# Layer 1's causal masking shared by VectorE, ScalarE and GpSimd in a two-layer attention and expert kernel

**Profiler page.** The page is one execution under the profiler, slowest core; times in us unless marked ns, Lnnn a source line. Parts: engine busy times, 40 slices in busy tenths (PEclk is TensorE's granted clock), DMA queues, the critical chain, the costliest instruction groups (busy, mean ns, idle before and its releaser), DMA issues.

```text
span 600.9 us, 10396 instructions
## 1 busy us (share of the span) xinstructions
PE 494.6 (82%) x3821; PEld 320.6 (53%) x3821; DVE 342.2 (57%) x921; ACT 216.2 (36%) x301; POOL 243.9 (41%) x292
## 2 busy tenths in 40 slices
PE   1797787999999999989888977947887788787992
PEld 0674432455644654563467845943455566563792
DVE  5654587577487757752236751325596888843131
ACT  1356232654455355538554601202231311110120
POOL 5567366233342433335422665552220220323154
PEclk9998698999999999999999999998998989979997
DMA  8306999663156225405699622312846283111320
GB/s 265 154 19 192 308 276 301 168 200 100 37 143 183 64 61 145 139 16 125 167 159 211 201 91 86 106 37 73 233 159 192 63 220 116 54 36 54 89 63 11
DMA packets 73731, 79.86 MB, mean 133 GB/s; under 512 B 11010, under 2 KB 50563, under 8 KB 73424
## 3 DMA queue, kind: packets, MB, share of 16 engines
q1 hardware_dynamic: 70824, 73.15, 44.0%
q0 software_dynamic: 2560, 5.58, 2.7%
q10 hardware_dynamic: 296, 0.47, 0.2%
HBM read 44.07 MB, written 35.72 MB: 133 GB/s over the span
## 4 chain that ended last, share of the span: by engine, by line
PE 54%; DVE 21%; POOL 7%; issue 5%; DMA 5%; ACT 4%; SPq 2%; POOLq 0%; DVEq 0%; ACTq 0%
PE ps_pair L1525 19%; PE ps_accum L1525 16%; PE ps_max_pair L1525 14%; DVE sb_work L1418 3%; POOL sb_rstd L594 2%; DVE sb_mpart L1178 2%; DVE sb_mpart L1187 2%; DVE sb_stats L1067 2%; POOL xe_scr L614 1%; PE ps_turn L1533 1%; PE ps_max_pair L1533 1%; PE ps_turn L1711 1%; SPq L368 1%; DVE sb_y_tmp L1076 1%; PE ps_turn L1525 1%
## 5 line engine op out<-in xcount | busy, mean ns | idle before, releaser
L1178 DVE TENSOR_REDUCE sb_mpart<-ps_max_pair 128x4 f32<-128x512 f32 x132 | 87.9, 687 | 42.2 <-PE ps_max_pair L1525 41.7
L909 ACT ACTIVATE sb_work<-ps_pair 128x1024 f32<-128x1024 f32 x80 | 80.9, 1025 | 61.1 <-PE ps_pair L1525 60.3
L1525 PE MATMUL ps_max_pair<-sb_ring,sb_m_sets 128*128 128x512 f32 x146 | 63.6, 465 | 6.9 <-DVE sb_mpart L1178 4.7
L671 POOL TENSOR_SCALAR_AFFINE_SELECT sb_work<-sb_work 128x512 f32<-128x512 f32 (+1 forms) x48 | 37.8, 792 | 63.9 <-ACT sb_work L909 63.9
L1525 PE MATMUL ps_pair<-sb_ring,sb_xsets 128*128 128x512 f32 x160 | 56.9, 442 | 2.1 <-ACT sb_work L909 1.3
L1525 PE MATMUL ps_accum<-sb_work,sb_v_aug 128*32 128x128 f32 (+3 forms) x768 | 57.2, 400 | 1.1 <-POOL sb_work L671 1.1
L1525 PE MATMUL ps_pair<-sb_ident_bf,sb_ones_bf 128*128 128x512 bf16 x177 | 45.3, 405 | 14.6 <-DMA sb_x<-y_scr 7.9
L1525 PEld LDWEIGHTS ps_max_pair<-sb_ring,sb_m_sets 128*128 128x128 f32 x146 | 26.3, 190 | 41.7 <-DVE sb_mpart L1178 25.5
L1418 DVE TENSOR_TENSOR sb_work<-ps_pair,sb_cst 128x1024 f32<-128x1024 f32 x32 | 37.5, 1213 | 3.1 <-PE ps_pair L1525 3.1
L1525 PEld LDWEIGHTS ps_pair<-sb_ident_bf,sb_ones_bf 128*128 128x128 bf16 x177 | 17.8, 104 | 35.8 <-DMA sb_x<-y_scr 8.1
L614 POOL DMA_INDIRECT xe_scr<-sb_exit_rows,sb_slot_all x16 | 15.9, 997 | 50.6 <-DVE sb_slot_all L1159 46.9
(11 more groups left out here) (255 smaller groups left out, 994.4 us busy)
## 6 DMA issues: line engine op xcount, KB each, us to landing
sb_ka_stk<-mk_scr SPq DMA_DIRECT2D x16, 512.0 KB
sb_expert_rows<-xe_scr SPq DMA_DIRECT2D x16, 258.0 KB, 2.8
sb_m_sets<-q_scr SPq DMA_DIRECT2D x16, 256.0 KB
xe_scr<-sb_cst SPq DMA_DIRECT2D x4, 1024.0 KB, 14.0
sb_mw<-in_mw SPq DMA_DIRECT2D x16, 256.0 KB, 5.9
sb_xsets<-k_scr SPq DMA_DIRECT2D x15, 256.0 KB
q_scr<-sb_qs SPq DMA_DIRECT2D x12, 256.0 KB, 3.6
k_scr<-sb_ks SPq DMA_DIRECT2D x12, 256.0 KB, 4.0
```

Source lines behind the costliest of these rows:

```text
L671: pool.affine_select(weights, weights, [[0, weights.shape[1]], [0, HL], [1, P]], ALU.is_ge, 0.0, base=0, channel_multiplier=-1).then_inc(s ...
L909: act.activation(unit_slots(i), pair[u % 2][:], ACT.Exp, scale=SCALE).then_inc(s["exp_done"], 1)
L1178: dve.tensor_reduce(mpart[:, m // NPAIR, m % NPAIR, :], max_banks[m % 2][:].rearrange("p (h k) -> p h k", h=HL), AX.X, ALU.max).then_inc(s ...
L1525: return pe.matmul(dst, lhsT, rhs, start=start, stop=stop, skip_group_check=True)
```

**Timings so far.**

| What | Value |
|---|---|
| median of 3 runs | 601.42 us (599.51 to 602.9) |
| profiled execution | 602.63 us, its span 600.9 us |
| TensorE busy, whole span | 494.6 us (82%) |
| VectorE busy, whole span | 342.2 us (57%) |
| ScalarE busy, whole span | 216.2 us (36%) |
| GpSimd busy, whole span | 243.9 us (41%) |
| VectorE's maskings in layer 1, first and last start | 433.7 and 526.2 us |

**Computes.**

```python
qkv = layernorm(x) @ W_attn + b_attn          # split in q, k, v, 16 heads of 8
q, k = elu(q) + 1, elu(k) + 1
# for each token, kv and ksum over all tokens up to and with it:
kv   = kv + k[..., :, None] * v[..., None, :]
ksum = ksum + k
y    = einsum('bhi,bhij->bhj', q, kv) / (einsum('bhi,bhi->bh', q, ksum)[..., None] + 1e-6)
x = x + y @ W_proj + b_proj
# then 0.5 * experts(layernorm(x)): 8 experts, best one of each token, 256 tokens each at most
```

**Modification.** VectorE masks only the first pair of each tile's scores. ScalarE copies the second pair into its slot of `work`, and GpSimd clears the late keys there in place with a select. TensorE's scores wait for the mask or for the copy, its answers for the mask and for the select. The scatters of sequences 0 and 1 are issued in two halves with other GpSimd work between them. Some of the semaphores of the expert choice and placing are merged, at the same places.

```diff
 # GpSimd
+            def clear_late_keys(b, t):
+                g = NT * b + t
+                pool.wait_ge(s["l1_copied"], g + 1)
+                part = work[:, (2 * g + 1) % 4].rearrange("p a (h q) -> p (a h) q", h=HL)
+                pool.affine_select(part, part, [[0, 2 * HL], [1, P]], ALU.is_ge, 0.0,
+                                   base=0, channel_multiplier=-1).then_inc(s["l1_cleared"], 1)
...
+            clear_late_keys(0, 0)
             for b in range(B):
+                clear_late_keys(b, 1)
+                if b >= 2:
+                    scatter(1, b - 2, 2, NT)
                 if b + 2 < B:
                     base(b + 2)
                 if b:
                     rsqrt(norm_of_exit(b - 1), (b - 1) % 2)
+                clear_late_keys(b, 2)
                 if b + 2 < B:
                     low_queries(b + 2)
-                if b:
-                    scatter(1, b - 1)
+                clear_late_keys(b, 3)
+                if b + 1 < B:
+                    clear_late_keys(b + 1, 0)
+                if b:
+                    scatter(1, b - 1, 0, 2 if b + 1 < B else NT)
 # ScalarE
+            def scores_in(b, t):
+                g = NT * b + t
+                act.wait_ge(s["l1_s"], 2 * g + 2)
+                if g >= 2:
+                    act.wait_ge(s["l1_y"], g - 1)
+                act.copy(work[:, (2 * g + 1) % 4], pair[1][:]).then_inc(s["l1_copied"], 1)
...
             def attend(b):
                 enters = b + 2 < B
+                scores_in(b, 1)
                 if b:
                     answers_turned(b - 1)
                 numerators(b, 0)
+                scores_in(b, 2)
...
                     z(b + 2, 1)
+                scores_in(b, 3)
+                if enters:
                     round_queries(b + 2)
...
                     router_exp(B + b - 1)
+                if b + 1 < B:
+                    scores_in(b + 1, 0)
                 numerators(b, 3)
 # VectorE
             def mask(b, t):
-                for pr in range(2):
-                    n = 2 * (NT * b + t) + pr
-                    dve.wait_ge(s["l1_s"], n + 1)
-                    if n >= 4:
-                        dve.wait_ge(s["l1_y"], (n - 4) // 2 + 1)
-                    dve.tensor_tensor(work[:, n % 4].rearrange("p a (h q) -> p (a h) q", h=HL),
-                                      pair[n % 2][:].rearrange("p a (h q) -> p (a h) q", h=HL),
-                                      bc(const("key_upto"), 2 * HL), ALU.mult).then_inc(s["l1_masked"], 1)
+                g = NT * b + t
+                dve.wait_ge(s["l1_s"], 2 * g + 1)
+                if g >= 2:
+                    dve.wait_ge(s["l1_y"], g - 1)
+                dve.tensor_tensor(work[:, 2 * g % 4].rearrange("p a (h q) -> p (a h) q", h=HL),
+                                  pair[0][:].rearrange("p a (h q) -> p (a h) q", h=HL),
+                                  bc(const("key_upto"), 2 * HL), ALU.mult).then_inc(s["l1_masked"], 1)
 # TensorE, scores(b, t) and answers(b, t)
-                        pe.wait_ge(s["l1_masked"], n - 1)
+                        pe.wait_ge((s["l1_masked"], s["l1_copied"])[pr], n // 2)
...
-                pe.wait_ge(s["l1_masked"], 2 * g + 2)
+                pe.wait_ge(s["l1_masked"], g + 1)
+                pe.wait_ge(s["l1_cleared"], g + 1)
```

More of the change, by code:

```diff
@@ L98 @@
 kv_mm kv_evac ym_mm yar_mm yar_evac y_sum proj_mm attn_base attn_x wr_sum wr_mid lg_mm lg_max lg_sub lg_scaled lg_exp
-top_cand top_max top_onehot top_sum top_rcp rank_mm rank_a rank_b rank_c rank_d rank_e rank_f rank_g
+top_cand top_onehot top_sum top_rcp rank_mm rank_a rank_b rank_c rank_d rank_e
 rank_j scattered xg0 xg1 xg2 xg3 xg_t xg_evac h_mm h_relu_a h_relu_v ye_mm ye_evac
 ye_kept0 ye_kept1 spill_in places_in kept0 kept1 kept2 left1 left2 l1_mm l1_z l1_min l1_exp l1_feat l1_hi l1_lo l1_khi l1_klo l1_vaug l1_kt
-l1_ktok l1_qkept l1_kkept l1_stk0 l1_stk1 l1_s l1_masked l1_kv l1_kvev l1_y l1_yev l1_yt l1_den l1_rcp
+l1_ktok l1_qkept l1_kkept l1_stk0 l1_stk1 l1_s l1_masked l1_copied l1_cleared l1_kv l1_kvev l1_y l1_yev l1_yt l1_den l1_rcp
 l1_yn l1_y1t l1_y1ev l1_out l1_base l1_x out_done consts_bf bias_prep""".split()
@@ L1051, in _ @@
                 keys_by_token(b)
+            scores_in(0, 0)
             for b in range(B):
@@ L1117, in choose @@
                                          scalar=0.0, in1=const("down"), op0=ALU.is_ge, op1=ALU.mult).then_inc(s["top_cand"], 1)
-                dve.wait_ge(s["top_cand"], r + 1)
-                dve.tensor_reduce(r1[1][:], r8[2][:], AX.X, ALU.max).then_inc(s["top_max"], 1)
-                dve.wait_ge(s["top_max"], r + 1)
+                dve.wait_ge(s["top_cand"], 2 * r + 1)
+                dve.tensor_reduce(r1[1][:], r8[2][:], AX.X, ALU.max).then_inc(s["top_cand"], 1)
+                dve.wait_ge(s["top_cand"], 2 * r + 2)
                 top = r1[1][:].unsqueeze(2).broadcast_to([P, NT, E])
@@ L1149, in place @@
                 dve.tensor_tensor(r1[7][:], r1[4][:], r1[5][:], ALU.add).then_inc(s["rank_e"], 1)
-                dve.wait_ge(s["rank_e"], 2 * r + 2)
-                dve.tensor_tensor(r1[7][:], r1[7][:], spare[:], ALU.subtract).then_inc(s["rank_f"], 1)
+                dve.wait_ge(s["rank_e"], 4 * r + 2)
+                dve.tensor_tensor(r1[7][:], r1[7][:], spare[:], ALU.subtract).then_inc(s["rank_e"], 1)
                 dve.wait_ge(s["top_rcp"], r + 1)
@@ L1155, in place @@
                                          op0=ALU.mult, op1=ALU.mult)
-                dve.wait_ge(s["rank_f"], r + 1)
-                dve.tensor_tensor(r1[7][:], r1[7][:], r1[6][:], ALU.mult).then_inc(s["rank_g"], 1)
-                dve.wait_ge(s["rank_g"], r + 1)
+                dve.wait_ge(s["rank_e"], 4 * r + 3)
+                dve.tensor_tensor(r1[7][:], r1[7][:], r1[6][:], ALU.mult).then_inc(s["rank_e"], 1)
+                dve.wait_ge(s["rank_e"], 4 * r + 4)
                 dve.tensor_tensor(places, r1[7][:], spare[:], ALU.add).then_inc(s["rank_j"], 1)
```

**Predicted.** Layer 1's attention was taken as bound by VectorE and TensorE in turn. Savings of 1.75 us a sequence, 2 us in the first two, made about 7.5 us, less 0.5: net 7, so 594.5 us, range 589.5 to 600.

**Effect.** Slower: a run takes 0.93% more time than it did.

The changed kernel took 609.45 us (median of 4, 603.1 to 611.89) beside 602.16 us before on the same chip: a ratio of 1.0093, interval 1.0051 to 1.0135. Run a second time, as the last experiment, it gave 1.0086 (1.0055 to 1.0117). It is slower by 0.9%, where 594.5 us, 1.2% faster, was forecast. A ratio compares fast executions alone, leaving out those over 1.5% above the fastest of their kernel, while a median counts all, so the two can differ by some tenths of a per cent.

A forecast was written before the change was run, and what follows sets the result against it.

The forecast's parts named there:

- VectorE is the fuller engine: Layer 1's attention: VectorE busy 81.57 of 97 us; moving 16 of 32 maskings removes about 19.4 us, not all on the path.
- The copy and the select in series, 2.1 us: Layer 1's attention, second pair of scores: about as long as two maskings, so little won where scores arrive last.
- Each sequence saves 1.75 us or more: Layer 1's attention: 1.75 us saved a sequence, 2 us each in the first two, about 7.5 us in all.
- 0.6 us at the scores behind the normalisation of the leaving sequence: First masking pair after the exit norm: halving saves about 1.15 us, counted as 0.6 because the next scores lose overlap.
- 1.15 us at the masking ahead of the placing: Second masking pair, in VectorE's own queue ahead of the placing: halving it saves 1.15 us.
- 0.5 us off, in all, for the reciprocal root: GpSimd's select and half scatter stand ahead of the reciprocal root on the chain: 0.5 us taken off the saving.
- Strongest way to slower: GpSimd's in-order queue delays answers and exit norms, 1 us at ten of 16 tiles: 605 us; slower by over 0.5%, 0.06.
- the forecast of 7 us: Whole kernel: about 7.5 us saved in layer 1's attention less 0.5 us for the root, net 7 us, giving 594.5 us.

The follow-up runs named there:

- the trace of equal clocks: The changed kernel run again unaltered, its last three sequences at the clocks of the kernel before; 608.18 us, ratio 1.0086.

**Why the prediction was wrong.**

The change gave half of VectorE's causal maskings in layer 1's attention to a ScalarE copy and a GpSimd select; 594.5 us was forecast, 7 us less than before, and the kernel took 609.45, beside 602.16. The main cause: at the first tile of layer 1's attention the copy stood behind another copy in ScalarE's queue and the select behind a reciprocal root in GpSimd's. TensorE's first answers started 5.84 us after the first masking instead of 3.07, after 2.15 us of idling, and in the 6 us behind that its clock was 0.54 in one trace and 0.50, the lower of its levels (1.2 GHz), in the other. With only these two instructions moved ahead in their queues, the kernel took 0.9986 of the time before, for 1.0086 and 1.0093 with the change as it was.

- *VectorE is the fuller engine, and half of its maskings go to engines with room: 19.4 us off it.* VectorE's busy time in the whole trace fell from 342.2 to 330.1 us, and to 324.7 us with the selects left out: the selects lengthened VectorE's own work by 5.4 us (by 3.9 us in a second trace, 328.6). That these engines had room was true of their mean, 22% and 20%, and told nothing of whether their queues were free when the scores came.
- *The copy and the select in series, 2.1 us, take as long as the two maskings, so where scores arrive last little is won.* This step failed. It added durations (1.01 and 1.09 us, both as forecast) and left out the queue positions: at the first tile 1.5 us of wait ahead of the copy and 1.7 us ahead of the select, so the place that was put at nothing cost 4 us. The two maskings before had one queue and took 2.36 us together, without such waits. And it priced no clock: with TensorE's idle 2.15 us filled with spare matmuls, which did not bring the answers earlier, what remained of the first sequence was 2.2 us shorter and the ratio 1.0035.
- *Each sequence saves 1.75 us or more: 0.6 us at the scores behind the normalisation of the leaving sequence, 1.15 us at the masking ahead of the placing.* In the third sequence the saving at the scores was right: from the end of the normalisation to the end of the scores 3.05 us became 2.38. That at the placing was 0.5 us: masking, state copy and their wait went from 2.86 to 2.35, since VectorE then waited 0.52 us for TensorE's state product. So 1.2 us for 1.75.
- *0.5 us off, in all, for the reciprocal root behind a select and half a scatter.* Mis-sized. In the third sequence, from the end of the statistics to the end of the leaving sequence's normalisation, 2.71 us became 4.03. Of the 1.3 us, 0.5 is the root starting late in GpSimd's queue (as much in the fourth sequence, nothing in the second); 0.8, in each of the three, was not in the forecast at all: the select that follows the root in GpSimd's queue held VectorE's normalisation, 1.88 us for 1.11. That eats the 1.2 us saved, and the third sequence came out even (+0.15 us in the trace of equal clocks), as did the second (0.00). The Trainium skill, page "SBUF — State Buffer", section "Who interferes with whom", says that GpSimd and some kinds of VectorE instruction share a pair of ports, which one instruction keeps for its whole length while the other engine stands still. The trace agrees: the longest of these normalisation instructions took 1.13 us, their median 0.34, and the long ones began 0.03 to 0.07 us behind the start of a select of 1.09.
- *Strongest way to slower: GpSimd's queue delays answers and normalisations at ten of 16 tiles by 1 us.* The right engine and too even a picture: the first sequence, with the first tile, held 4 of the 5 us, and ScalarE's queue had nearly as large a part in its wait (1.5 us beside 1.7).

Even with the selects free of charge, left out, the kernel took 0.9936 of the time before, 3.9 us less, where the forecast of 7 us had them paid for. With the first tile's copy and select moved ahead and the later selects held back behind the normalisations it took 0.9964 (0.9923 to 1.0004), which can't be told from no difference. Open: the halved scatters were not run by themselves. Their part can't be told from that of the select between them; with the selects out the root started on time. Copy and select of the first tile were moved together, so their shares are read from the trace alone. The last sequence's 0.9 us stayed with the first tile moved ahead (24.75 us for 23.88 before, at the same clock), and its cause stays open. What the kernels did outside the attention stretch was read from single traces only.

**What to carry to other kernels.**

When work moves to an engine with room, ask at each place, the first above all, what stands ahead of it in that engine's in-order queue at that moment, and what its next instruction will collide with; durations and mean load don't say it. A wait of TensorE costs its own length and, if the clock falls behind it, more: here 2.15 us of idling were followed by some 2 us lost to the clock. So price a pipeline's first fill by itself. And a GpSimd instruction that follows, in its queue, the result VectorE is waiting for will run beside VectorE's next instruction: put it behind, or make it wait. Here that made single sequences about 1 us shorter; a gain in the whole time isn't shown.

**What the runs showed of the hardware.**

VectorE's normalisation of four 128x128 tiles took 1.11 us by itself, 1.88 us beside one select of 128x1024 on GpSimd, and 2.68 us beside two, with no semaphore between them: the profile books it as "issue". VectorE's masking out of PSUM showed no such stretch: 1.19 to 1.23 us in the changed kernel, and 1.21 to 1.22 us in the kernels with moved selects, where seven of them had a select beside them for 1.06 to 1.09 us.

TensorE's clock made single executions hard to compare: the last sequence took 22.21 us at a clock of 1.00 in one execution of the changed kernel and 24.77 us at 0.86 in another. The fall behind the first tile's wait was in all three traces in which TensorE idled there, for 2.15, 2.15 and 2.34 us (0.54, 0.50 and 0.50 in the 6 us behind it), and in none of the four in which the select came early or was left out, or spare matmuls filled the wait (1.00 in each).
